# A decoder layer in one program: other slots for the input rounding, the output's statistics and the feed-forward loads

**Profile.** The page is one execution under the profiler, slowest core; times in us unless marked ns, Lnnn a source line. Parts: engine busy times, 40 slices in busy tenths (PEclk is TensorE's granted clock), DMA queues, the critical chain, the costliest instruction groups (busy, mean ns, idle before and its releaser), DMA issues.

```text
span 1981.2 us, 31819 instructions
## 1 busy us (share of the span) xinstructions
PE 1900.6 (96%) x11460; PEld 1056.7 (53%) x11460; DVE 1495.3 (75%) x2632; ACT 1124.2 (57%) x2117; POOL 981.4 (50%) x968
## 2 busy tenths in 40 slices
PE   7999999999999898999999999999999899999997
PEld 4677777777777544444444444444444334444443
DVE  3566666666675667788888888888888439999997
ACT  3345444444444526888888888888887653333330
POOL 3455546555465423444444445445443237666664
PEclk9999999999999869999999999999999879999999
DMA  5665565655646521334443333334343300111111
GB/s 169 173 165 142 145 166 134 158 140 141 171 117 165 141 78 40 120 111 125 138 141 112 106 108 107 111 104 119 119 120 118 131 28 12 44 43 43 65 43 43
DMA packets 149899, 220.56 MB, mean 111 GB/s; under 512 B 41847, under 2 KB 50551, under 8 KB 148999
## 3 DMA queue, kind: packets, MB, share of 16 engines
q1 hardware_dynamic: 140078, 216.96, 38.0%
q10 hardware_dynamic: 9664, 1.58, 0.5%
HBM read 83.95 MB, written 32.02 MB: 59 GB/s over the span
## 4 chain that ended last, share of the span: by engine, by line
PE 65%; DVE 14%; DMA 7%; POOL 6%; issue 3%; SPq 2%; ACT 2%; ACTq 0%; DVEq 0%; POOLq 0%
PE bank L1287 9%; PE bank L1322 9%; PE bank L1616 8%; PE bank L85 7%; PE bank L86 6%; PE bank L87 6%; PE bank L1330 5%; PE bank L1592 5%; PE bank L577 4%; DMA xa_den<-inv 3%; PE bank L631 2%; DVE sa_mneg L703 2%; PE bank L644 2%; DVE sa_xnat L717 2%; DVE xa_mneg L1365 2%
## 5 line engine op out<-in xcount | busy, mean ns | idle before, releaser
L1365 DVE TENSOR_REDUCE xa_mneg<-bank 128x1 f32<-128x512 f32 x1024 | 643.7, 683 | 134.3 <-PE bank L1330 132.5
L1186 ACT ACTIVATE xa_prob<-bank 128x512 f32<-128x512 f32 x1024 | 549.0, 605 | 88.0 <-PE bank L1322 84.8
L1330 PE MATMUL bank<-xa_kst,xa_qst 48*128 48x512 f32 x1024 | 386.0, 462 | 14.5 <-DMA xa_kst<-xa_part_k 8.9
L1322 PE MATMUL bank<-xa_qst,xa_kst 49*128 49x512 f32 x1024 | 367.4, 447 | 15.5 <-ACT xa_prob L1186 15.2
L468 ACT ACTIVATE sa_prob<-bank 128x512 f32<-128x512 f32 x256 | 152.2, 598 | 333.7 <-PE bank L631 332.9
L1322 PEld LDWEIGHTS bank<-xa_qst,xa_kst 49*128 49x128 f32 x1024 | 167.5, 188 | 305.1 <-ACT xa_prob L1186 248.1
L1287 PE MATMUL bank<-xa_prob,xa_v 128*32 128x512 f32 x2048 | 280.0, 619 | 0.0
L1524 POOL TENSOR_TENSOR ff_total<-ff_prod,ff_mag 128x512 f32<-128x512 bf16 x128 | 194.3, 1518 | 96.7 <-DVE ff_mag L1640 96.7
L1330 PEld LDWEIGHTS bank<-xa_kst,xa_qst 48*128 48x128 f32 x1024 | 165.4, 188 | 55.5 <-DVE xa_mneg L1365 37.4
L703 DVE TENSOR_REDUCE sa_mneg<-bank 128x2 f32<-128x512 f32 x256 | 164.1, 682 | 35.1 <-PE bank L644 34.9
L1568 ACT ACTIVATE ff_gelu<-bank 128x512 bf16<-128x512 f32 x128 | 75.7, 593 | 156.7 <-PE bank L1616 156.7
(11 more groups left out here) (191 smaller groups left out, 3626.9 us busy)
## 6 DMA issues: line engine op xcount, KB each, us to landing
xa_qst<-xa_part_q SPq DMA_DIRECT2D x192, 128.0 KB, 3.5
xa_kst<-xa_part_k SPq DMA_DIRECT2D x192, 128.0 KB, 2.8
sa_qst<-sa_part_qh SPq DMA_DIRECT2D x64, 256.0 KB, 4.1
sa_kst<-sa_part_kh SPq DMA_DIRECT2D x64, 256.0 KB, 5.4
xa_den<-inv SPq DMA_DIRECT2D x64, 256.0 KB
sa_xraw<-xT SPq DMA_DIRECT2D x32, 256.0 KB, 4.3
sa_qst<-sa_part_ql SPq DMA_DIRECT2D x32, 256.0 KB, 4.0
sa_kst<-sa_part_kl SPq DMA_DIRECT2D x32, 256.0 KB, 5.8
```

The source lines that it names most:

```text
L1186: act.activation(prob[place[e]][:, :], banks[eb[e]][:, :], ACT.Exp, scale=X_SCALE)\
L1322: pe.matmul(banks[eb[e]][:, :], kst[u % 3][rows_of, head // 2, t * P:(t + 1) * P], qst[u % 3][rows_of, head // 2, :], start=True, stop=Tru ...
L1330: pe.matmul(banks[mb[m]][:, :], qst[u % 3][rows_of, n // 8, t * P:(t + 1) * P], kst[u % 3][rows_of, n // 8, :], start=True, stop=True).the ...
L1365: dve.tensor_reduce(mneg[:, u % 2, column:column + 1], banks[mb[m]][:, :], AX.X, ALU.max, negate=True).then_inc(s_mfree, 1)
```

**Old kernel.**

| | before |
|---|---|
| median of 3 runs | 1977.44 us (1976.67 to 1979.93) |
| the profiled execution | 1983.12 us, span 1981.2 us |
| PE, DVE, ACT, POOL busy in the span | 96%, 75%, 57%, 50% |
| PE busy, mean granted clock, 1000 to 1400 us | 396.2 of 400 us, 1.00 |
| the same, 1520 to 1560 us | 30.8 of 40 us, 0.79 |
| the same, 1560 to 1600 us | 38.2 of 40 us, 0.85 |
| the same, 1600 to 1640 us | 39.4 of 40 us, 0.81 |
| the same, 1700 to 1900 us | 200.0 of 200 us, 1.00 |

**Reference program.**

```python
x = _layernorm(x + attn(x))               # 16 heads of 32, lora_linear q, k, v, o
# cross-attention: x, c are (16, 256, 512); channels are the 256 rows
q = einsum('oc,bct->bot', Wq, x) + bq     # k, v from c in the same way
scores = einsum('bhkt,bhks->bhts', q, k) * SCALE
out = einsum('bhts,bhks->bhkt', softmax(scores), v)
x = _layernorm(x + einsum('oc,bct->bot', Wo, out) + bo)
# feed-forward: _qdot rounds both operands to float8_e4m3
gate, ff1 = _qdot(x, w_gating[0]), _qdot(x, w_gating[1])
x = _layernorm(x + _qdot(gelu(gate) * ff1, w_linear))
```

**Patch.** The output's first statistics (L1389) run on VectorE three slots after the addition, and GpSimd's part five slots after it instead of two. The high and low parts of x and c are made by chunk of 128 rows, in two instructions at slots of their own instead of one; the semaphores count four for a batch instead of two. The weights of the feed-forward phase load beside slot 1032 instead of 1022, and the rows of its second and third pair beside slot 1086 instead of 1046. The linear matmuls of the feed-forward phase wait for the rounded products one by one instead of for all 16.

```diff
+    HIGH_AT = {"x": (-14, -11), "c": (0, 5)}
...
-    def high_x(act, wait, b):
+    def high_x(act, wait, b, i):
         wait.wait_ge(s_x1[b % 4], 16 * (b // 4 + 1))
         if b:
             wait.wait_ge(s_pj, at["q", 2 * b - 1] + 1)
-        act.activation(xh[:, :, :], x1[b % 4][:, :, :], ACT.Copy).then_inc(s_hi, 1)
+        act.activation(xh[:, i, :], x1[b % 4][:, i, :], ACT.Copy).then_inc(s_hi, 1)
...
-    def low_c(engine, wait, b):
-        wait.wait_ge(s_hi, 2 * b + 2)
-        engine.tensor_tensor(cl[:, :, :], craw[:, :, :], ch[:, :, :].bitcast(F32),
+    def low_c(engine, wait, b, i):
+        wait.wait_ge(s_hi, 4 * b + 2 + i + 1)
+        engine.tensor_tensor(cl[:, i, :], craw[:, i, :], ch[:, i, :].bitcast(F32),
                              ALU.subtract).then_inc(s_low, 1)
...
-            if (b := batch(slot, -13)):
-                low_x(pool, wait, b)
-            if (b := batch(slot, 1)):
-                low_c(pool, wait, b)
-            for job in jobs_in.get(slot - 2, []):
+            for i in range(CC):
+                if (b := batch(slot, HIGH_AT["x"][i] + 1)):
+                    low_x(pool, wait, b, i)
+                if (b := batch(slot, HIGH_AT["c"][i] + 1)):
+                    low_c(pool, wait, b, i)
+            for job in jobs_in.get(slot - 5, []):
...
-            if (b := batch(slot, -14)):
-                high_x(act, wait, b)
-            if (b := batch(slot, 0)):
-                high_c(act, wait, b)
+            for i in range(CC):
+                if (b := batch(slot, HIGH_AT["x"][i])):
+                    high_x(act, wait, b, i)
+                if (b := batch(slot, HIGH_AT["c"][i])):
+                    high_c(act, wait, b, i)
...
-                wait.wait_ge(s_hi, 2 * b + (1 if name == "q" else 2))
-                wait.wait_ge(s_low, 2 * b + (1 if name == "q" else 2))
+                wait.wait_ge(s_hi, 4 * b + (2 if name == "q" else 4))
+                wait.wait_ge(s_low, 4 * b + (2 if name == "q" else 4))
...
-                    wait.wait_ge(s_pjfree, n + 1)
-                    dve.bn_stats(stats[:, t, :], x[:, t, :]).then_inc(s_bn, 1)
+            for job in jobs_in.get(slot - 3, []):
+                if job[0] == "o":
+                    _, b, t = job
+                    wait.wait_ge(s_pjfree, at[job] + 1)
+                    dve.bn_stats(stats[:, t, :], x1[b % 4][:, t, :]).then_inc(s_bn, 1)
...
         sp.dma_start(wo[:, :, :], wo_dram).then_inc(s_wo, 16)
-        yield
+        for _ in range(4):
+            yield
         left.stacks(wait, 2)
         load(1)
         load(2)
 
-        for _ in range(PRELUDE - 2 + 2 * HT):
+        for _ in range(PRELUDE - 5 + 2 * HT):
             yield
...
             wait.wait_ge(s_wo, 16)
-            wait.wait_ge(s_hq, HT * (p + 1))
             wait.wait_ge(s_sum, n - 1)
             if n < 2:
                 left.bank(wait, (7, 2)[n])
             for h in range(HT):
+                wait.wait_ge(s_hq, HT * p + h + 1)
                 last = pe.matmul(lb[n % 2][:, :], hq[p % 2][:, h, t * P:(t + 1) * P],
...
-FFN_AT = [1022, 1046, 1070, 1078, 1086, 1094, 1108]
+FFN_AT = [1032, 1046, 1070, 1078, 1086, 1094, 1108]
```

More of the change, by code:

```diff
@@ L960, in load_c @@
     def load_c(sp, wait, b):
-        wait.wait_ge(s_hi, 2 * b)
-        wait.wait_ge(s_low, 2 * b)
+        wait.wait_ge(s_hi, 4 * b)
+        wait.wait_ge(s_low, 4 * b)
         sp.dma_start(craw[:, :, :], rows(a["c"], b)).then_inc(s_c, 16)
-    def high_x(act, wait, b):
+    def high_x(act, wait, b, i):
         wait.wait_ge(s_x1[b % 4], 16 * (b // 4 + 1))
@@ L968, in high_x, with high_c @@
             wait.wait_ge(s_pj, at["q", 2 * b - 1] + 1)
-        act.activation(xh[:, :, :], x1[b % 4][:, :, :], ACT.Copy).then_inc(s_hi, 1)
-    def high_c(act, wait, b):
+        act.activation(xh[:, i, :], x1[b % 4][:, i, :], ACT.Copy).then_inc(s_hi, 1)
+    def high_c(act, wait, b, i):
         wait.wait_ge(s_c, 16 * (b + 1))
@@ L974, in high_c, with low_x @@
             wait.wait_ge(s_pj, at["v", b - 1, 1] + 1)
[L975 to L979, removed]
+        act.activation(ch[:, i, :], craw[:, i, :], ACT.Copy).then_inc(s_hi, 1)
+    def low_x(engine, wait, b, i):
+        wait.wait_ge(s_hi, 4 * b + i + 1)
+        engine.tensor_tensor(xl[:, i, :], x1[b % 4][:, i, :], xh[:, i, :].bitcast(F32),
                              ALU.subtract).then_inc(s_low, 1)
-    def low_c(engine, wait, b):
-        wait.wait_ge(s_hi, 2 * b + 2)
-        engine.tensor_tensor(cl[:, :, :], craw[:, :, :], ch[:, :, :].bitcast(F32),
+    def low_c(engine, wait, b, i):
+        wait.wait_ge(s_hi, 4 * b + 2 + i + 1)
+        engine.tensor_tensor(cl[:, i, :], craw[:, i, :], ch[:, i, :].bitcast(F32),
                              ALU.subtract).then_inc(s_low, 1)
@@ L1089, in gpsimd @@
         yield
-        low_x(pool, wait, 0)
+        for i in range(CC):
+            low_x(pool, wait, 0, i)
         yield
-        low_c(pool, wait, 0)
+        for i in range(CC):
+            low_c(pool, wait, 0, i)
         yield
@@ L1157, in scalar @@
         yield
-        high_x(act, wait, 0)
+        for i in range(CC):
+            high_x(act, wait, 0, i)
         high_w("k")
         yield
-        high_c(act, wait, 0)
+        for i in range(CC):
+            high_c(act, wait, 0, i)
         high_w("v")
```

**Effect.** The kernel now needs 1.2% less time.

| | before | after |
|---|---|---|
| median, runs taken together | 1978.68 us (1976.67 to 1984.80) | 1955.47 us (1950.01 to 1959.97) |
| the profiled execution | 1983.12 us, span 1981.2 us | 1950.01 us, span 1948.2 us |
| ratio, 95% interval | | 0.9876, 0.9842 to 0.9910 |

The change makes the kernel 23 us faster, 1.2%. The two profiled executions lie 33 us apart, because that of before was slower than its median and that of after the fastest of its runs; sums over the two traces therefore come to 33 and not to 23 us.

What follows compares the result with a forecast made beforehand. The prediction took TensorE to bound the kernel almost everywhere, so only removed TensorE idle time counted. Its parts of 4, 3, 2 and 3 us summed to 12 us, giving 1966 us, range 1954 to 1975.

Steps and rivals of the forecast that it cites:

- The middle: Long middle: splitting ScalarE's input rounding and moving the statistics would save a third of TensorE's 13.1 us exponential waits, about 4 us.
- The weights: Before the feed-forward phase: loading weights ten slots later would end a key-stack wait but add a stall; net gain 3 us.
- the key stack's 8.9 us wait: TensorE stands 8.9 us while the last key stack queues behind 4 MB of feed-forward weights; claimed to go.
- a new stall of TensorE near 6 us: Softmax sums behind the weights land 13 us later; VectorE stops its maxima, TensorE runs out of banks, near 6 us.
- the chain of the forecast: Late softmax sums hold VectorE's reciprocal, VectorE stops its maxima, TensorE runs out of banks: a stall near 6 us.
- the half clock: After the new stall, TensorE would run as slowly as before: 1.86 us against 0.99 for eight value matmuls.
- The rows of the next pairs: At slot 1046 they would no longer delay the sums, inverse and 3.69 us denominator chain; about 2 us.
- a later chain: The later sums, inverse and denominator chain that the moved rows would meet instead of slot 1046's; no separate size given.
- The single waits of the linear matmuls: At the end, waiting singly lets 14 of 16 start early instead of waiting 4.6 us; about 3 us.
- The feared reversal: Context's second half, made at slot 5, needed at 10, stops TensorE 0.8 us in 16 batches: no gain, 1978 us.

**Why the prediction was right in direction and half right in size.**

The forecast was 12 us, added up from 4, 3, 2 and 3 us for the parts below, 1966 us in a range from 1954 to 1975; the change gave 23 us, 1955.5 us. The main cause of the gain is that VectorE's first statistics of an output no longer stand in the slot of the addition: with these and GpSimd's part behind them moved alone in the old kernel, the stretch from the first output projection to the last value projection fell from 695.0 to 674.6 us, and with VectorE's statistics alone put back in the new one it rose from 676.5 to 692.1 us. The measured time lies inside the range by 1.5 us, and partly by luck: the largest part had the wrong mechanism and gave far more than forecast, and a cost of 6.6 us that the forecast lacked took some of it back.

The runs, each told by what differed. The stretches are on TensorE, from one trace each: the middle from the first output projection to the last value projection, the transition from there to the last output projection, the feed-forward part from there to the last matmul. The clock is the mean granted one of the transition.

| kernel | median us | traced execution us | middle | transition | clock | feed-forward |
|---|---|---|---|---|---|---|
| before | 1978.7 | 1983.1 | 695.0 | 137.9 | 0.84 | 312.4 |
| the change | 1955.5 | 1950.0 | 676.5 | 124.1 | 0.94 | 314.4 |
| the change, VectorE's statistics back | 1969.2 | 1969.0 | 692.1 | 124.7 | 0.92 | 314.6 |
| the change, input split back | 1952.0 | 1950.6 | 676.6 | 123.9 | 0.94 | 314.4 |
| the change, weights back | 1960.8 | 1959.4 | 676.8 | 132.5 | 0.88 | 314.4 |
| the change, rows back | 1950.2 | 1947.8 | 675.0 | 123.7 | 0.94 | 314.3 |
| the change, last batch's statistics early | 1950.9 | 1948.5 | 677.4 | 125.5 | 0.92 | 307.5 |
| before, with the statistics moved | 1965.3 | 1975.0 | 674.6 | 142.6 | 0.81 | 320.4 |

- **The middle, forecast at 4 us, gave 18.5 us. This is the step that failed.** The forecast took TensorE's listed waits for the exponentials, 13.1 us, as all that could be won, and credited a third of them to the input split and the statistics together. The cost was not in that list. Addition, statistics and aggregation held VectorE for about 1.6 us (0.75 + 0.69 + 0.18); after it the maxima came at its pace, 0.6 us each, and TensorE's matmuls for them started 0.6 us apart; each was shown as busy for 0.5 us, with a score matmul between two of them, so that no gap was left to list. Three slots later the same work costs TensorE about 0.6 us less per output (7.30 against 6.71 us to the next value projection). The listed waits for the exponentials were 13.1 us before, 11.9 after, and 11.4 with the statistics put back. The waits of the weight loads for VectorE's maxima, which the forecast did not read, follow the cost, though 11 us of difference are not all of the 18.5: from 830 to 1500 us they were 24.9 us in 78 pieces before, 13.9 in 51 after, 25.0 in 78 with VectorE's statistics put back, and 14.3 in 52 in the old kernel with the statistics moved. Undoing the input split alone left the middle at 676.6 us: its share is zero within what these runs resolve.

The Trainium skill, in "Perfetto Trace Analysis", section "Identifying the Most-Contended Engine", says that the matmul busy share is a poor measure of how near TensorE is to its limit, and points to the arithmetic done in the time and to the busy share of the weight loads instead. The traces agree. Between 1000 and 1400 us, before (PE, then PEld, DVE, ACT and POOL busy):

```profile
1000.00:1400.00 400.00, 396.20 (x2416) 181.31 (x2412) 336.17 (x578) 329.62 (x624) 186.37 (x195) 1.00 0.39 114
```

After:

```profile
1000.00:1400.00 400.00, 397.49 (x2476) 185.43 (x2468) 341.92 (x593) 333.56 (x654) 197.37 (x218) 1.00 0.40 115
```

Matmul busy time rose by 0.3%, weight-load busy time by 2.3%; the same work took 2.7% less time over the middle (676.5 against 695.0 us).

- **The weights, forecast at 3 us net, are worth 5 to 8 us:** with them alone back the median rose by 5.3 us and the transition by 8.4 us. The forecast had the key stack's 8.9 us wait go and a new stall of TensorE near 6 us come: the sums of the softmax, issued behind the weights, would keep VectorE from its maxima until TensorE had no free bank. The first wait went, and VectorE did wait for the sums. SyncE's issues in the changed kernel, 1505 to 1550 us:

```profile
1512.84 0.92 SPq L1498 DMA_DIRECT2D ff_wg<-wg_rounded  x2
1513.80 0.43 SPq L1499 DMA_DIRECT2D ff_wo<-wo_rounded  x1
1515.56 0.58 SPq L1046 DMA_DIRECT2D xa_sums<-xa_oc  x1
1516.87 1.23 SPq L1038 DMA_DIRECT2D xa_qst<-xa_mrow  x2
```

VectorE's timeline, the reciprocal of these sums:

```profile
1526.36 0.25 DVE L1406 RECIPROCAL xa_sums<-xa_sums 128x16 f32<-128x16 f32 x1 [5.53 <-DMA xa_sums<-xa_oc]
```

VectorE waits 5.53 us for 8 KB that were issued 10.8 us earlier (1515.56 to 1526.36; the forecast had some 13 us). TensorE stands for 3.4 us, not 6: when VectorE stopped at 1520.83 us, it still had two pairs of score matmuls and the output projection to run. Its timeline from the last of them:

```profile
1522.87 0.50 PE L1337 MATMUL bank<-xa_kst,xa_qst 48*128 48x512 f32 x1
1526.73 0.50 PE L1329 MATMUL bank<-xa_qst,xa_kst 49*128 49x512 f32 x1 [3.36 <-DMA xa_qst<-xa_mrow]
```

What ended this wait was the row of maxima, another small transfer behind the weights, which the forecast did not name. VectorE had gone on with its maxima only 0.2 us earlier, so the chain of the forecast may have held TensorE as long; the two were not tried apart. That the half clock would follow was right, but it was shorter: the granted clock was 0.50 (1.2 of 2.4 GHz) from 1543 to 1553 us before, after TensorE had stood for 8.9 us, and 0.62 from 1526 to 1535 us after. With the weights alone back, TensorE was idle for 15.0 us of the transition against 9.1, at a mean clock of 0.88 against 0.94.

The small transfers wait behind the weights: all of these go through SyncE's one queue, and from 1513.0 to 1526.7 us the DMA engines were busy for 0.84 of the time. Issuing them from another queue was not tried. "DMA: Bandwidth & Descriptors" of the Trainium skill, section "Queues, rings and completion order", says that a DMA engine consumes the descriptors of one ring in order; the 10.8 us of the sums agree with it.

- **The rows of the next pairs, forecast at 2 us, gave nothing that is shown:** with them alone back, and the weights at their new place, the transition took 123.7 us against 124.1 and the kernel 1950.2 us. The forecast had noted that they would meet a later chain.
- **The single waits of the linear matmuls, forecast at 3 us, gave 4.9 us,** all at the very end (23.9 to 19.0 us; the 24 groups before that differ by 0.2 us in all, so the extra waits cost nothing). They were not undone alone, but all six traced kernels that have them take 19.0 us there, and the two that lack them 23.9 and 24.8 us. TensorE's timeline at the end, before:

```profile
1951.60 3.62 PE L1592 MATMUL bank<-ff_wo,ff_hq 128*128 128x512 bf16 x16
1959.84 15.67 PE L1592 MATMUL bank<-ff_wo,ff_hq 128*128 128x512 bf16 x64 [4.62 <-DVE ff_hq L1647]
```

After:

```profile
1923.51 6.64 PE L1603 MATMUL bank<-ff_wo,ff_hq 128*128 128x512 bf16 x29
1931.15 0.39 PE L1603 MATMUL bank<-ff_wo,ff_hq 128*128 128x512 bf16 x1 [1.00 <-DVE ff_hq L1658]
1931.76 10.75 PE L1603 MATMUL bank<-ff_wo,ff_hq 128*128 128x512 bf16 x48 [0.21 <-DVE ff_hq L1658]
```

The 4.62 us wait became 1.00 and 0.21 us, 3.4 us less. The rest goes with the clock, which the forecast left out: after the long wait the granted clock averaged 0.90 (1960 to 1976 us) and 64 matmuls took 0.245 us each; after the short ones it was 1.00 (1929 to 1943 us) and 48 took 0.224 us each.

- **What the forecast did not see: a cost of 6.6 us at the start of the feed-forward phase.** ScalarE scales the last batch's outputs six slots after the projection. GpSimd's factors for it, once four slots ahead, are now one slot ahead, and feed-forward work is woven between. ScalarE waits 13.3 us for them instead of 3.3 us, and the gelus behind it come late. With the last batch's statistics early again, the stretch to the 4th group of linear matmuls is 31.2 us as before. With only VectorE's statistics back and GpSimd's part left late, the cost stays (feed-forward 314.6 us), so GpSimd's later place is enough to make it.
- **The feared reversal did not come:** that the second half of the context, now made at slot 5, would come late and stop TensorE in each batch. No wait of a projection's matmuls for it is listed between 700 and 1700 us, and whole or split, the middle is the same.

Open: of the 33 us between the two traces the parts above make some 25 (18.5, 8.4 and 4.9 less 6.6). The start differs by 2.7 us, and the transition by 5.4 us more than the weights explain (137.9 against 132.5 us). The old kernel with the statistics moved even has a transition of 142.6 us, though it differs from the change with the weights back only in the rows' place, the input split and, at the end, the single waits. The traces put such differences on the clock. In these two TensorE was idle for 14.3 and 15.0 us of the transition, at a mean clock of 0.81 and 0.88; an estimate from that, 0.19 of 142.6 us against 0.12 of 132.5 us, gives 27 and 16 us lost, which covers the 10.1 us. It also differs from one execution of a kernel to the next: of the nine of the old kernel with the statistics moved, the five at a mean clock of 0.976 or more took 1959 to 1965 us, and the four at 0.973 or less 1972 to 1977 us, the traced one among them. So no part of the program is shown as the cause of these 10 us. Why the second stretch at half clock is long before (0.50 from 1588 to 1614 us) and short after (0.59 from 1572 to 1580 us) was not tried.

**What to carry to other kernels.**

In a loop whose TensorE is shown as always busy, compare the time between two like instructions, and the waits of the weight loads, not the matmuls' listed waits alone: here a burst on another engine that handed back banks late showed as spacing, not as idle time. Spread what hits that engine in one slot over several, so that it can hand banks back in between. Before moving a producer later, look at its last round, where other work is woven in and its consumer may be only a slot away; and ask what small transfer stands behind a bulk load in the same queue.

**What the runs showed of the hardware.**

A stop of TensorE of only 3.4 us was followed by half speed: eight value matmuls took 1.86 us from 1528.59 us against 0.99 us ahead of it, and the granted clock was 0.62 from 1526 to 1535 us. In the four other traced kernels with the weights beside slot 1032, stops of 3.3 to 3.5 us were each followed by 4 us at a granted clock of 0.50 to 0.55. Two instructions of half the size in place of one on ScalarE and GpSimd (64 more of them in all) cost nothing that the time of the kernel shows (1952.0 us whole, 1955.5 us split, with intervals that overlap).
